# Mix factors in neighbouring pairs on different rows of TensorE, and a recurrence whose turnings come a chunk later

**Trace summary.** The page is one execution under the profiler, slowest core; times in us unless marked ns, Lnnn a source line. Parts: engine busy times, 40 slices in busy tenths (PEclk is TensorE's granted clock), DMA queues, the critical chain, the costliest instruction groups (busy, mean ns, idle before and its releaser), DMA issues.

```text
span 2426.7 us, 31481 instructions; the slowest of 8 cores (2415.8 to 2426.7 us)
## 1 busy us (share of the span) xinstructions
PE 1951.6 (80%) x10240; PEld 879.3 (36%) x10240; DVE 1117.0 (46%) x1621; ACT 851.5 (35%) x1546; POOL 379.8 (16%) x398
## 2 busy tenths in 40 slices
PE   2799899623337787678999999878885799999998
PEld 2233333322323333223444444333332344444444
DVE  6788788546654333453222223433335422222355
ACT  6224233323324677632121102367763312120122
POOL 1010110234450000552000000000044300001000
PEclk9799999855558899889999999989998899999999
DMA  9511111653310000102222225100010032224344
GB/s 223 93 40 53 44 44 51 147 107 87 88 58 12 10 1 1 27 10 35 44 35 37 44 37 93 18 10 10 1 27 1 9 61 36 38 42 78 79 148 156
DMA packets 93309, 129.41 MB, mean 53 GB/s; under 512 B 41856, under 2 KB 59392, under 8 KB 93152
## 3 DMA queue, kind: packets, MB, share of 16 engines
q0 software_dynamic: 28928, 71.05, 16.5%
q1 hardware_dynamic: 64224, 56.35, 7.7%
HBM read 156.48 MB, written 29.36 MB: 77 GB/s over the span
## 4 chain that ended last, share of the span: by engine, by line
PE 67%; DVE 11%; issue 9%; ACT 6%; DMA 3%; POOL 2%; SPq 1%; DVEq 1%; ACTq 0%; POOLq 0%
PE ps L1813 23%; PE pw L1943 9%; PE pw L1264 5%; PE pw L781 4%; PE ps L2001 3%; PE pw L805 3%; PE pw L1326 3%; PE ps L1307 2%; PE pw L2025 2%; PE ps L1312 2%; PE ps L753 2%; PE pw L1337 1%; DMA arena<-v_d 1%; POOL arena L1788 1%; DVE arena L1128 1%
## 5 line engine op out<-in xcount | busy, mean ns | idle before, releaser
L1813 PE MATMUL ps<-arena 128*128 128x512 bf16 x2816 | 620.7, 383 | 33.1 <-DVE arena L1831 33.1
L1813 PEld LDWEIGHTS ps<-arena 128*128 128x128 bf16 x2816 | 275.4, 98 | 378.0 <-issue 49.6
L1831 DVE SCALAR_TENSOR_TENSOR arena<-ps,arena 128x512 bf16<-128x512 f32 x176 | 131.5, 750 | 465.0 <-ACT arena L1824 465.0
L1824 ACT ACTIVATE arena<-ps,arena 128x512 bf16<-128x512 f32 x176 | 121.0, 687 | 522.7 <-PE ps L1813 522.6
L1943 PE MATMUL pw<-arena 128*128 128x512 bf16 x1056 | 228.2, 379 | 0.0
L1452 ACT ACTIVATE arena<-ps,arena 128x512 bf16<-128x512 f32 (+1 forms) x448 | 204.8, 525 | 30.0 <-PE ps L1312 27.9
L1591 DVE TENSOR_TENSOR arena<-pw,arena 64x512 bf16<-64x512 f32 x64 | 44.0, 688 | 235.5 <-ACT arena L1467 235.5
L1943 PEld LDWEIGHTS pw<-arena 128*128 128x128 bf16 x1056 | 103.3, 98 | 124.6
L1800 POOL DMA_DIRECT2D arena<-w1p x44 | 23.5, 536 | 709.0 <-PE ps L1813 416.6
L1264 PE MATMUL pw<-arena 128*128 128x512 bf16 x512 | 129.5, 399 | 1.2 <-DVE arena L1959 1.2
L805 PE MATMUL pw<-arena 128*128 128x512 bf16 x512 | 124.1, 391 | 6.9 <-ACT arena L717 5.4
(11 more groups left out here) (181 smaller groups left out, 2716.7 us busy)
## 6 DMA issues: line engine op xcount, KB each, us to landing
arena<-w1p POOLq DMA_DIRECT2D x44, 512.0 KB, 5.2
arena<-w2p POOLq DMA_DIRECT2D x32, 352.0 KB, 5.6
arena<-x POOLq DMA_DIRECT2D x16, 512.0 KB, 4.2
out<-arena SPq DMA_DIRECT2D x16, 512.0 KB, 2.6
arena<-x SPq DMA_DIRECT2D x3, 2048.0 KB, 20.9
arena<-wqkv POOLq DMA_DIRECT2D x2, 3072.0 KB, 25.1
kk_d<-arena SPq DMA_DIRECT2D x32, 128.0 KB, 2.1
rq_d<-arena SPq DMA_DIRECT2D x32, 128.0 KB, 2.0
```

The source lines that it names most:

```text
L1813: i = e.e.matmul(m.pb[2 * (n % 2) + a], y.w1[p % 4][:, k * 256 + a * 128:k * 256 + a * 128 + 128], m.xn_at(k, t * 512, 512), start=(k == 0 ...
L1824: e.e.activation(y.ggb[n % 2], m.pb[2 * (n % 2) + 1], AF.Gelu, bias=y.b1v[:, 2 * p + 1:2 * p + 2]).then_inc(s("g_gg"), 1)
L1831: e.e.scalar_tensor_tensor(y.h4[p][:, t * 512:(t + 1) * 512], m.pb[2 * (n % 2)], y.b1v[:, 2 * p:2 * p + 1], y.ggb[n % 2], ALU.add, ALU.mul ...
```

**Timings so far.**

- median of 3 runs: 2430.0 us (2429.64 to 2521.2)
- profiled execution: 2428.3 us, span 2426.7 us on the slowest core
- TensorE busy: 1951.6 us (80%)
- VectorE busy: 1117.0 us (46%)
- ScalarE busy: 851.5 us (35%)
- GpSimd busy: 379.8 us (16%)
- granted TensorE clock, mean of the cores: 0.903 to 0.906 of full speed

**Reference program.**

```python
xx = shift(x) - x
t5 = tanh((x + xx * tmx) @ maa_w1).reshape(B, T, 5, 32)
m = einsum('btfe,fec->fbtc', t5, maa_w2)          # the five mix factors
xw, xk, xv, xr, xg = (x + xx * (tm_f + m[f]) for f in "wkvrg")
r, k, v = xr @ Wr, xk @ Wk, xv @ Wv
g = silu(xg @ Wg)
w = tdecay + tanh(xw @ td_w1) @ td_w2
decay = exp(-exp(w))
def step(S, inp):                                  # 16 heads of 64
    kv = k_t[..., :, None] * v_t[..., None, :]
    y = einsum('bhi,bhij->bhj', r_t, S + u * kv)
    return (d_t[..., None] * S + kv, y)
yn = groupnorm(y per head) * ln_w + ln_b
s = (yn * g) @ Wo
out = x + s * silu(ffn(xn))
```

**Change tried.** In stage 1 the matmuls of the mixes of v and g for one group of channels now stand next to each other, ahead of both projections; VectorE reads both before it multiplies k. The mixes of w and k go in pairs (w from row 0, k from row 32 of the operands; v from row 64, g from row 0 of another tile), two in each of the first eight blocks of the next projections, and those of r follow, one a block. In stage 2 chunk c - 3 is turned in step c in place of c - 2, and behind the state update in place of before it; ScalarE computes the norm factors ahead of the state copies and copies the turned output before the squares; the stores of the turned output move with it. No work is added or removed but one more step of the loop.

```diff
--- before.py
+++ after.py
@@ -445,21 +445,25 @@
 
 def mix_at(u, f, ct):
 
-    if f in "wkr":
-        return 40 * u + 8 * "wkr".index(f) + ct
+    if f in "wk":
+        return 40 * u + 2 * ct + "wk".index(f)
+    if f == "r":
+        return 40 * u + 16 + ct
     return 40 * u + 24 + 2 * ct + "vg".index(f)
 
 
 def quad_at(u, f, half):
 
-    if f in "wkr":
-        return 10 * u + 2 * "wkr".index(f) + half
+    if f in "wk":
+        return 10 * u + 2 * half + "wk".index(f)
+    if f == "r":
+        return 10 * u + 4 + half
     return 10 * u + 6 + 2 * half + "vg".index(f)
 
 
 def next_mixes(j):
 
-    return [("wkr"[i // 8], i % 8) for i in range(3 * j // 2, 3 * (j + 1) // 2)]
+    return [("w", j), ("k", j)] if j < 8 else [("r", j - 8)]
 
 
 def bank_at(u, n):
@@ -590,8 +594,8 @@
     v = e.e
     dve_p1_zeros(e, m, s)
     dve_xx(e, m, s, 0)
-    for f in "wkr":
-        for ct in range(8):
+    for j in range(16):
+        for f, ct in next_mixes(j):
             dve_mix(e, m, s, 0, f, ct)
             if ct % 4 == 3:
                 dve_oper(e, m, s, 0, f, ct // 4)
@@ -602,11 +606,11 @@
             if ct < 7:
                 dve_scan(e, m, s, u, ct + 1)
             dve_mix(e, m, s, u, "v", ct)
+            dve_mix(e, m, s, u, "g", ct)
             e.wait_ge(s("p1_e2"), n + 1)
             e.wait_ge(s("p1_kf"), n + 1)
             e.wait_ge(s(f"p1_krst{n % 2}"), 32 * (n // 2))
             v.tensor_tensor(m.okk[n % 2], m.kf[n % 2], m.e2[n % 2], ALU.mult).then_inc(s("p1_kk"), 1)
-            dve_mix(e, m, s, u, "g", ct)
             if ct % 4 == 3:
                 dve_oper(e, m, s, u, "v", ct // 4)
             e.wait_ge(s("p1_e1"), n + 1)
@@ -813,19 +817,19 @@
     e.wait_ge(s("consts_v"), CONSTS_V)
     pe_t5(e, m, s, 0, 0)
     pe_t5(e, m, s, 0, 1)
-    for f in "wkr":
-        for ct in range(8):
+    for j in range(16):
+        for f, ct in next_mixes(j):
             pe_mix(e, m, s, 0, f, ct)
-            if f == "k" and ct == 3:
-                pe_td1(e, m, s, 0)
+        if j == 9:
+            pe_td1(e, m, s, 0)
     pe_td2(e, m, s, 0, 0)
     for u in range(NT):
         for ct in range(8):
             if ct < 7:
                 pe_td2(e, m, s, u, ct + 1)
             pe_mix(e, m, s, u, "v", ct)
+            pe_mix(e, m, s, u, "g", ct)
             pe_kr(e, m, s, u, ct, 0)
-            pe_mix(e, m, s, u, "g", ct)
             pe_kr(e, m, s, u, ct, 1)
             if ct > 0:
                 pe_diag(e, m, s, u, ct - 1)
@@ -911,9 +915,10 @@
         e.wait_ge(s("p2_dv"), c - 2)
         sync_chunk(e, m, s, c)
         sync_gate(e, m, s, c - 1)
-        if c % 4 == 3 and c >= 7:
-            sync_yt(e, m, s, c // 4 - 1)
+        if c % 4 == 0 and c >= 8:
+            sync_yt(e, m, s, c // 4 - 2)
     sync_gate(e, m, s, NC - 1)
+    sync_yt(e, m, s, NC // 4 - 2)
     sync_yt(e, m, s, NC // 4 - 1)
 
 
@@ -961,7 +966,7 @@
     RQ, KK = m.rqc[c % 3], m.kkc[c % 3]
     bank = m.pb[T_BANK].bitcast(BF16)
     wait_chunk_loaded(e, s, c)
-    e.wait_ge(s("p2_yt"), c - 3)
+    e.wait_ge(s("p2_yt"), c - 4)
     for j in range(8):
         i = t.transpose(bank[:, j * 128:(j + 1) * 128], KK[:, j * 128:(j + 1) * 128], m.identb)
     i.then_inc(s("p2_tm"), 1)
@@ -1009,7 +1014,7 @@
     t = e.e
     bank = m.pb[T_BANK].bitcast(BF16)
     e.wait_ge(s("p2_fin"), c + 1)
-    e.wait_ge(s("p2_kkt"), min(c + 4, NC))
+    e.wait_ge(s("p2_kkt"), min(c + 5, NC))
     e.wait_ge(s("p2_yt"), c)
     for j in range(8):
         i = t.transpose(bank[:, j * 128:(j + 1) * 128], m.yng[c % 2][:, j * 128:(j + 1) * 128], m.identb)
@@ -1023,47 +1028,47 @@
     e.wait_ge(s("p1_g"), 8 * NT)
     pe_scores2(e, m, s, 0)
     pe_update2(e, m, s, 0)
-    for c in range(NC + 2):
+    for c in range(NC + 3):
         if c + 1 < NC:
             pe_scores2(e, m, s, c + 1)
         if c < NC:
             pe_out2(e, m, s, c)
-        if c >= 2:
-            pe_turn2(e, m, s, c - 2)
         if c + 1 < NC:
             pe_update2(e, m, s, c + 1)
+        if c >= 3:
+            pe_turn2(e, m, s, c - 3)
 
 
 def act_p2(e, m, s):
     sc = e.e
     e.wait_ge(s("p2_sz"), 2)
-    for c in range(-1, NC + 2):
+    for c in range(-1, NC + 3):
         if c + 1 < NC:
             e.wait_ge(s("p2_tm"), c + 2)
             e.wait_ge(s("p2_um"), c)
             sc.activation(m.kkt[(c + 1) % 2], m.pb[T_BANK].bitcast(BF16), AF.Copy).then_inc(s("p2_kkt"), 1)
+        if 0 <= c - 1 < NC:
+            p = c - 1
+            e.wait_ge(s("p2_red"), p + 1)
+            sc.activation(m.st2[p % 2], m.st2[p % 2], AF.Ln, scale=1.0 / 64, bias=m.cc[GN_EPS]).then_inc(s("p2_rs"), 1)
+            e.wait_ge(s("p2_rs"), 2 * p + 1)
+            sc.activation(m.st2[p % 2], m.st2[p % 2], AF.Exp, scale=-0.5).then_inc(s("p2_rs"), 1)
         if c + 1 < NC:
             e.wait_ge(s("p2_S"), 2 * (c + 1) + 1)
             e.wait_ge(s("p2_ym"), c)
             for o in range(2):
                 sc.activation(m.Sbf[(c + 1) % 2].rearrange("p (ct o e) -> p ct o e", ct=8, o=2)[64 * o:64 * o + 64, :, o, :],
                               m.Sst[64 * o:64 * o + 64, :].rearrange("p (ct e) -> p ct e", ct=8), AF.Copy).then_inc(s("p2_sbf"), 1)
-        if 0 <= c - 1 < NC:
-            p = c - 1
-            e.wait_ge(s("p2_red"), p + 1)
-            sc.activation(m.st2[p % 2], m.st2[p % 2], AF.Ln, scale=1.0 / 64, bias=m.cc[GN_EPS]).then_inc(s("p2_rs"), 1)
-            e.wait_ge(s("p2_rs"), 2 * p + 1)
-            sc.activation(m.st2[p % 2], m.st2[p % 2], AF.Exp, scale=-0.5).then_inc(s("p2_rs"), 1)
+        if c >= 3:
+            p = c - 3
+            e.wait_ge(s("p2_ytm"), p + 1)
+            e.wait_ge(s(f"p2_yst{(p // 4) % 2}"), 16 * (p // 8))
+            sc.activation(m.yt[(p // 4) % 2].rearrange("p (g t) -> p g t", g=8)[:, :, (p % 4) * 128:(p % 4 + 1) * 128],
+                          m.pb[T_BANK].bitcast(BF16).rearrange("p (g t) -> p g t", g=8), AF.Copy).then_inc(s("p2_yt"), 1)
         if 0 <= c < NC:
             e.wait_ge(s("p2_ysb"), c + 1)
             e.wait_ge(s("p2_red"), c)
             sc.activation(m.sq2, m.ysb[c % 2], AF.Square).then_inc(s("p2_sq"), 1)
-        if c >= 2:
-            p = c - 2
-            e.wait_ge(s("p2_ytm"), p + 1)
-            e.wait_ge(s(f"p2_yst{(p // 4) % 2}"), 16 * (p // 8))
-            sc.activation(m.yt[(p // 4) % 2].rearrange("p (g t) -> p g t", g=8)[:, :, (p % 4) * 128:(p % 4 + 1) * 128],
-                          m.pb[T_BANK].bitcast(BF16).rearrange("p (g t) -> p g t", g=8), AF.Copy).then_inc(s("p2_yt"), 1)
 
 
 def dve_masks2(e, m, s, c):
```

**After the run.** New time over old: 0.9747, so faster.

The kernel after takes 2368.8 us (median of 4 runs, 2364.5 to 2479.1) against 2429.8 us before (median of 4): a ratio of 0.9747, 95% interval 0.9715 to 0.978, which is 61 us. Runs in which the cores of a die were granted a lower clock and took longer (here 2479.08 us after and 2521.2 us before) are left out of every ratio in this document, but not out of the medians. The other three runs of the kernel after took 2364.5, 2365.0 and 2372.6 us. The profiled execution took a span of 2371.0 us on its slowest core, against 2426.7 us.

The account below looks back on a forecast made before the run. The prediction took a ring through the turning to bound the recurrence before, and VectorE's own work after. From 2430 us it took 55 us gained there and 1 us lost in the mixes: 2376 us, range 2360 to 2400.

Parts of the forecast that it names:

- main mechanism: Recurrence: turning a chunk later and norm factors ahead of state copies remove VectorE's waits of 3.06 and 2.24 us a chunk.
- Both terms of the sum: Recurrence gains 55 us, mixes lose 1 us: 2430 - 55 + 1 = 2376 us.
- the ring of the recurrence: Per chunk: VectorE's gated product releases TensorE's turning, its bank is copied out, then next K is turned, scored, masked; 15.18 us.
- second wait: Recurrence: VectorE waits 2.24 us before the normalisation, which stands behind the state copies on ScalarE; this wait should go.
- What bounds the new chunk: Recurrence: VectorE's own work remains, 15.18 - 3.06 - 2.24 = 9.9 us a chunk.
- The size of the recurrence's gain: Recurrence: 12 chunks x 4.9 = 59 us, some 4 us given back, gain 55 us.
- handovers: Recurrence: a chunk taken as 10.3 us instead of 9.9, for handovers and more overlap with GpSimd.
- the loads and the extra step: Recurrence: the extra last step and the loads, which meet the weight prefetch early, give back some 4 us.
- the pairs gain nothing: Projections: pairs spare TensorE at most 16 times 0.2 us a tile; little comes out, as its idle is mostly VectorE's.
- The cost of the bunched mixes: Projections: 1 us lost in all, between 5 gained and 8 lost.
- VectorE's backlog: Value and gate projections: two mixes a step instead of one and a half put VectorE behind in the first half.

**Why the prediction was right.**

The forecast was 2376 us with 2360 to 2400 as the range; 2368.8 us was measured. Direction, range and main mechanism held. Both terms of the sum were too small, the gain by 11 us and the loss by some 6 to 9 us, and they partly cancelled. The range did not need that luck: with either term alone put right the sum gives 2365 or 2385 us.

**The main cause: the turning left the ring of the recurrence, and ScalarE's order freed VectorE of its second wait.** Before, each chunk's gated output had to be turned through TensorE and copied out of PSUM bank 0 before the K of the next chunk in the queue could be turned through the same bank, and the masks waited for that. With the turning a chunk later and behind the state update its input was long ready, and with the norm factors ahead of the state copies the normalisation no longer waited for them. A chunk went from 15.18 to 9.70 us. The changed recurrence alone, with the mixes as they were, took 2360.8 us against 2429.2 us, a gain of 68.4 us. This is shown by taking the two parts apart. With the turning moved alone (a chunk later, behind the update, its copy ahead of the squares) a chunk took 12.03 us and the kernel 2389.9 us, a gain of 39 us. With the norm factors moved alone a chunk took 12.85 us and the kernel 2401.2 us, by the ratio a gain of 31 us. The two effects on a chunk add up without a remainder (3.15 and 2.33 us of 5.48).

**What bounds the new chunk: right.** The forecast was that VectorE's own work remains, 15.18 less its two waits, 9.9 us. After the change VectorE waits 0.17 us in a chunk of 9.70 us, as it did at the same place before.

**The size of the recurrence's gain: too small by 11 us.** The forecast took 10.3 us a chunk, with 0.4 us for handovers and for more overlap with GpSimd, 12 such chunks, and 4 us given back by loads and the extra step: 55 us. The traces have 256.4 us before and 190.2 us after, which is 66.2 us, and 12 x 5.48 = 65.8 us. There was no handover to pay: the gated product took 2.53 us, as before, and GpSimd's work beside it 3.15 us, as before. That is 12 x 0.6 = 7 of the 11 us. The other 4 us are the loads and the extra step. The loads did cost something: two of the 12 chunks waited for one and took 10.28 and 11.50 us, 2.4 us in all. But the way to the first gated product was 1.4 us shorter (49.0 against 50.4 us), and so were the last three periods with what follows them, by 1.3 us, so that nothing was given back in sum.

**That the pairs gain nothing: right.** The forecast said that TensorE's idle time before a mix is VectorE's and that saved TensorE time would hardly come out. TensorE's busy time in mixes fell by 7.2 us and its wait before them grew by 7.3 us. With v and g paired alone the kernel took 2363.6 us, against 2360.8 us without any pair. The pairs of w and k mostly did not form at all (7 to 9 of 32 a core started together): with w, k and r reordered alone TensorE was busy 62.1 us with mixes, not less than the 61.0 us without. The Trainium skill, page "TensorEngine Tiling (Array Packing)", section "Key Properties", says that different tiles of the array can load and multiply in parallel; the trace agrees (two matmuls of 512 columns on different rows in 0.39 us together, where one alone took 0.37 to 0.39).

**The cost of the bunched mixes: mis-sized.** The forecast put it at 1 us, between 5 gained and 8 lost; the recurrence begins 9.6 us later on the mean of the cores (to within some 2 us), and by the times the mixes cost 7 us (68.4 - 61.0). It had VectorE's backlog, but no term for TensorE's clock. With only w, k and r reordered the kernel took 2375.9 us, 15.1 us more than with the recurrence alone. Two things were seen. The additions of x for w and for k fall due together and hold the next mix for up to 1.76 us; on the core that kept its clock the value and gate projections of the second tile took 51.8 us against 50.6, so this costs 1.2 us. And on the seven other cores TensorE's clock fell to the lower level twice in that stretch, its mean was 0.91 and they needed 56.0 us, so this costs 4.2 us more. With the same order spread to one and a half mixes a step the second fall was gone, a hit core lost 1.5 us and not 4.2, the value and gate stretches of the second and third tile came back from 55.5 and 53.6 us to 52.0 and 51.6 us on the mean of the cores, and the kernel took 2372.5 us. The stretches with the k and r projections follow the clock as well: 41.8 us at a mean of 1.00, and 43.2 us at 0.96 on every core with w, k and r reordered.

**What stays open.** Three moves made the lag (a chunk later, behind the update, the copy ahead of the squares), and no run tells which of them is needed. Which cores the clock's first fall hits is open as well. It comes 2.1 to 2.7 us into a pause that all these kernels have, and hit 3 of 32 cores with the old order of the mixes, 7 of 8 with v and g paired, 7 of 8 with w, k and r reordered and 3 of 8 with both, in one execution of each kernel; that the order alone decides this is not shown. It goes with 15.1 us lost with w, k and r reordered and about 7 with both, whose runs lie 8 us apart (2364.5 to 2372.6 us), but does not settle that difference. Why the loads of two chunks come late is open too.

**What to carry to other kernels.**

Look in a pipelined loop for work that shares a buffer with the next round though the next round doesn't need it, and let it lag until its input is always ready; in this kernel the gain could be read beforehand as the sum of the waits on the busiest engine of the ring, 5.30 us read and 5.48 us measured a chunk. A short operation that stands behind a longer one in an engine's list can hide a second such wait, as the norm factors did behind the state copies, and here the two gains added up. Packing small matmuls side by side brought nothing where TensorE waited for their reader, and bunching them cost twice: once in the queue of the reader, and again in a second fall of TensorE's clock behind a pause where the other orders had one fall or none.

**What the runs showed of the hardware that was not expected.**

- The same program kept TensorE's clock on one core and lost it on others in the same execution. With w, k and r reordered, core 0 was at 1.00 in every step of 4 us from 240 to 300 us, and core 1 fell to 0.50 and 0.63, though both have the same pause with the same mixes in it. The difference was 51.8 against 56.0 us for the stretch.
- Behind the same pause a fall of the clock cost some 1.5 us or 4.2 us by the order of the work that followed. With one fall (14 cores, in four kernels) the stretch was 1.5 us longer; with two mixes a step a second fall followed on each of the 10 cores that had the first.
- VectorE's gated product and GpSimd's addition, which overlap, took 2.53 and 3.15 us both at 15.18 and at 9.70 us a chunk, so working without pause cost VectorE nothing in this overlap. The last of the 16 gated products, with GpSimd idle, took 1.22 us.
- With the recurrence alone changed, all 8 cores ran projections from 236 to 296 us at a granted clock of 1.00. Eight matmuls of 512 columns took 1.90 us there, the last one's 0.38 us included: (1.90 - 0.38) / 7 = 0.217 us from start to start.
